# A two-layer "or" block's first matmul, Wo1, recast as seven products over halves of the batch (1 core)

## The diff under test

Wo1 gets the seven-product scheme as well, over quadrants of the weights and halves of the batch: with two halves of the 2048-row contraction it becomes 14 entries of four quarters, and each matmul has 256 columns, not 512. One PSUM bank then holds two output tiles. All pieces of Wo1's weights go through four slots of split weights, two of them in the unused half columns of XO; P1, P2, Q7 and Q3 load 16 pieces, and Q5, Q6, Q7 and P4 add 16 more with accumulating transfers. VectorE makes eight sums of operands and six combinations of products. The two fields of the pair are transposed earlier (quarters 95 to 109, before 95 to 119), and the gather of the rows in no pair is interleaved with the accumulating transfers. The diff, cut to its core:

```diff
 P1, P2, Q5, Q6, Q7, P4, Q3 = range(7)
-ORDER = [(P1, P2, Q5, Q6, Q7, P4, Q3), (P1, P2, Q5, Q3, Q6, Q7, P4), (P1, P2, Q5, Q6, Q7, P4, Q3)]
+ORDER = [(P1, P2, Q5, Q6, Q7, P4, Q3), (P1, P2, Q5, Q3, Q6, Q7, P4), (P1, P2, Q5, Q6, Q7, P4, Q3),
+         (P1, P2, Q5, Q3, Q6, Q7, P4)]
 BANK_A, BANK_B = 4, 0
 IDLE_PRODUCTS, IDLE_BETWEEN = 36, 4
 
@@ -68,12 +72,13 @@
     return (m + 4) % 8
 
...
-STAGE_ENTRY = [0, 7, 14]
-
-STAGE_HALVES = [1, 1, 2]
-OZ, Z, TOP = 28, 32, 40
-ENTRIES = 42
-QUARTERS_OF = [4] * OZ + [8] * (Z - OZ) + [4] * (ENTRIES - Z)
+STAGE_ENTRY = [0, 7, 14, 28]
+
+STAGE_HALVES = [1, 1, 2, 2]
+FIRST_MATRIX = [0, 1, 2, 4]
+O, Z, TOP = 28, 42, 50
+ENTRIES = 52
...
 def raw_slot(n):
-    if n >= 2 * OZ:
-        return (n - 2 * OZ) % 7
+    if n >= 2 * Z:
+        return (n - 2 * Z + R_SLOT) % 7
     if n in R_PIECES:
         return R_SLOT + R_PIECES.index(n) % 3
     s, half = stage_of(n // 2), half_of(n // 2)
     if s == 0 and product_of(n // 2) in (Q6, P4):
         return 2 + n % 2
-    return 2 * (half if s == 2 else s) + n % 2
+    return 2 * (half if s >= 2 else s) + n % 2
+
+
+
+
+
+def w_slot(n):
+    return (2, 0, 1, 3)[n % 4] if 2 * O <= n < 2 * Z else n % 2
+
+
+def slot_free(n):
+    if n < 2:
+        return 0
+    if n in (2 * O, 2 * O + 3):
+        return FIRST[O - 1 if n == 2 * O else O]
+    return 2 * max(i for i in range(n) if w_slot(i) == w_slot(n)) + 2
+
+
+SPLIT_W = {n: slot_free(n) for n in range(2, PIECES)}
+
+SPLIT_W.update({79: 155, 80: 156, 81: 157})
 
 
 
 RAW_LOADED, W_SUMMED = {}, {}
 _loads, _sums = [0, 0, 16, 16, 0, 0, 0], [0] * 7
 for _n in range(PIECES):
-    _j, _slot = product_of(_n // 2) if _n < 2 * OZ else None, raw_slot(_n)
+    _j, _slot = product_of(_n // 2) if _n < 2 * Z else None, raw_slot(_n)
     if _j is None or _j in LOADED:
         _loads[_slot] += 16
     RAW_LOADED[_n] = _loads[_slot]
...
 KEPT = [{P1: "C11", P2: "C22", Q6: "C12", Q7: "C22"}, {P1: "C11", Q5: "C22", Q6: "C12"},
-        {P1: "C11", Q6: "C12", Q7: "C22"}]
+        {P1: "C11", Q6: "C12", Q7: "C22"}, {P1: "C11", Q5: "C22", Q6: "C12"}]
 
 COMBINED = [{P2: ("C11", 9, 10), Q7: ("C22", 2, 3), Q3: ("C12", 1, 1)},
             {P2: ("C11", 2, 3), Q6: ("C12", 2, 3), Q7: ("C22", 1, 2)},
-            {P2: ("C11", 2, 3), Q7: ("C22", 2, 3), Q3: ("C12", 1, 1)}]
+            {P2: ("C11", 2, 3), Q7: ("C22", 2, 3), Q3: ("C12", 1, 1)},
+            {P2: ("C11", 2, 3), Q6: ("C12", 3, 4), Q7: ("C22", 1, 2)}]
 S1, S3, S2, S4 = range(4)
...
+    (3, S1, 0): (115,), (3, S1, 1): (119,), (3, S3, 0): (122,), (3, S2, 0): (123,),
+    (3, S3, 1): (126,), (3, S4, 0): (127,), (3, S2, 1): (130,), (3, S4, 1): (131,),
...
-            5: (55, 56, 59, 60), 6: (95, 99, 103, 107), 7: (111, 112, 117, 119)}
+            5: (55, 56, 59, 60), 6: (95, 97, 99, 101), 7: (103, 105, 107, 109)}
...
+        def w_part(n, ws):
+
+            r = w_slot(n)
+            if r < 2:
+                return WO[:, r, ws, :].rearrange("p (j c) -> p j c", j=4)
+            return XO[:, 4 * (r - 2):4 * (r - 1), ws, 256:512]
+
+        def w_tile(n, ws, i, k):
+
+            r = w_slot(n)
+            if r < 2:
+                return WO_t[:, r, ws, i, k, :]
+            at = 256 + P * (k % 2)
+            return XO[:, 4 * (r - 2) + 2 * i + k // 2, ws, at:at + P]
+
+        def raw_chunks(n):
+            return WR[:, raw_slot(n), :].rearrange("p (j c) -> p j c", j=4)
 
...
+        def or_sum(j, half):
+
+            if j == Q5:
+                return XR[:, V_BUF + 1, 4 + 2 * half:6 + 2 * half, :].rearrange("p k (h b) -> p (k h) b", h=2)
+            k0, b = {Q7: (0, 1), Q6: (0, 0), Q3: (4, 0)}[j]
+            return XR[:, 6 + half, k0:k0 + 4, half_batch(b)]
...
+            if s == 3:
+                k = 2 * m + (4 if which in ("C12", "C22") else 0)
+                return XR[:, 3, k:k + 2, half_batch(1 if which in ("C21", "C22") else 0)]
...
-                             (59, 51), (55, 52), (60, 53), (61, 54), (62, 55)):
+                             (59, 51), (55, 52), (60, 53), (61, 54), (62, 55),
+                             (63, 60), (68, 61), (69, 62), (70, 63), (71, 68), (76, 69), (77, 70), (78, 71), (79, 76)):
                 load_after(n, split)
-            for n in range(63, PIECES - 1):
+            for n in range(2 * Z, PIECES - 1):
...
-            pool.wait_ge(x_lo, x_done(entry_of(2, Q3, 1), 1))
-
-            for f in range(F):
+            def add_pieces(j, half):
+                for h in range(2):
+                    add_piece(3, j, h, half)
...
+            for half in range(2):
+                add_pieces(Q5, half)
+            pool.wait_ge(x_lo, x_done(entry_of(2, Q3, 1), 1))
+            rest_rows(0)
+            for half in range(2):
+                add_pieces(Q6, half)
+            rest_rows(1)
+            add_pieces(Q7, 0)
+            add_pieces(P4, 0)
+            add_piece(3, Q7, 0, 1)
+            add_pieces(P4, 1)
+            add_piece(3, Q7, 1, 1)
+            for f in range(2, F):
+                rest_rows(f)
...
-                nc.scalar.activation(WO[:, n % 2, 0, :], WR[:, slot, :], ACT.Copy).then_inc(w_hi, 1)
+                    act.wait_ge(quarter, slot_free(n))
+                nc.scalar.activation(w_part(n, 0), raw_chunks(n), ACT.Copy).then_inc(w_hi, 1)
 
...
+                if O <= e < Z:
+
+                    to = XO[:, x_slot(e):x_slot(e) + 4, 0, half_batch(0)]
+                    nc.scalar.activation(to, source(e, 0, regs), ACT.Copy, scale=scale).then_inc(x_hi, 2)
+                    return
...
+            def activate_two(which, i, bank=None):
+
+                for m in range(2 * i, 2 * i + 2):
+                    to = place(3, which, i)[:, m % 2, :]
+                    nc.scalar.activation(to, to if bank is None else two_tiles(bank)[:, m % 2, :], FUNC[3],
+                                         bias=bias_of(3, which, m)).then_inc(c_out[which], 1)
...
+                if O <= e < Z:
+                    j, i = product_of(e), m // 2
+                    if not last_half(e) or m % 2 == 0 or j not in (*KEPT[3], P4):
+                        return
+                    act.wait_ge(quarter, t + 1)
+                    bank = (BANK_B if j == Q5 else BANK_A) + i
+                    if j == P4:
+                        activate_two("C21", i, bank)
+                        return
+                    if j == P1 and i == 0:
+
+                        act.wait_ge(pair_sums, KT)
+                    nc.scalar.activation(place(3, KEPT[3][j], i), two_tiles(bank), ACT.Copy).then_inc(kept, 1)
+                elif e < O:
...
-                V_.tensor_tensor(WO[:, n % 2, 1, :], WR[:, raw_slot(n), :], WO[:, n % 2, 0, :].bitcast(FP32),
-                                 ALU.subtract).then_inc(w_lo, 1)
+                V_.tensor_tensor(w_part(n, 1), raw_chunks(n), w_part(n, 0).bitcast(FP32), ALU.subtract)\
+                    .then_inc(w_lo, 1)
...
+            def combine_two(j, which, i):
+
+                dve.wait_ge(kept, kept_count(3, {"C11": P1, "C12": Q6, "C22": Q5}[which], i))
+                dve.wait_ge(quarter, FIRST[entry_of(3, j, 1)] + 2 * i + 2)
+                one = place(3, which, i)
+                two = two_tiles({"C11": 6, "C12": BANK_B, "C22": BANK_A}[which] + i)
+                if which == "C12":
+                    one, two = two, one
+                V_.tensor_tensor(place(3, which, i), one, two, ALU.add if which == "C11" else ALU.subtract)\
+                    .then_inc(dve_ev, 1)
...
-                        split_w(t // 2 + 1)
-                    for kk in range(2):
+                    for n, at in SPLIT_W.items():
+                        if at == t:
+                            split_w(n)
+                    for kk in range(1 if O <= e + 1 < Z else 2):
                         if m == split_at[kk] and 2 <= e + 1 < ENTRIES:
...
-            def product(bank, slot, i, x0, first, last, before_k=None, cols=slice(0, B)):
+            def product(to, n_w, i, x0, first, last, before_k=None, cols=slice(0, B)):
                 for k in range(4):
                     if before_k is not None:
                         before_k(k)
                     for n, (ws, xs) in enumerate(((0, 0), (0, 1), (1, 0))):
-                        mm = nc.tensor.matmul(PS[:, bank, cols], WO_t[:, slot, ws, i, k, :], XO[:, x0 + k, xs, cols],
+                        mm = nc.tensor.matmul(to, w_tile(n_w, ws, i, k), XO[:, x0 + k, xs, cols],
                                               start=first and k == 0 and n == 0, stop=last and k == 3 and n == 2,
                                               skip_group_check=True)
...
-            def or_free(m):
-                if m < 4:
-                    pe.wait_ge(c_out["C21"], 8 + m + 1)
+            def or_bank_ready(j, i):
+
+                if j == P1:
+                    pe.wait_ge(c_out["C21"], 8 + i + 1)
+                elif j == P2:
+                    pe.wait_ge(c_out["C21"], 8 + 2 + i + 1)
+                elif j == Q5:
```

(138 more changed lines are left out.)

44 lines of the change are left out of this document (16 added, 28 removed).

## What the kernel has to compute

```
B = 512 rows; 8 fields of 1024 columns, gathered from 8 tables by ids
x_not = iv[:, not_idx]                                    # 2 fields
t     = tanh(relu(x_not @ Wn1 + bn1) @ Wn2 + bn2)         # replaces those 2 fields in iv
def pair_fuse(pairs, W1, b1, W2, b2):                     # W1 is 2048 x 1024, W2 is 1024 x 1024
    v = concat(iv[:, pairs[:, 0]], iv[:, pairs[:, 1]])    # 2048 columns
    return relu(v @ W1 + b1) @ W2 + b2
z = (pair_fuse(and_pairs, Wa1, ba1, Wa2, ba2).sum(1)      # 2 pairs
     + pair_fuse(or_pairs, Wo1, bo1, Wo2, bo2).sum(1)     # 1 pair
     + iv[:, fields in no pair].sum(1)) / count
h = relu(concat(z, dense_ctx) @ W_top1 + b_top1)
h = relu(h @ W_top2 + b_top2)
y = h @ W_top3                                            # 512 x 1, float32
```

## Baseline

| what | before |
|---|---|
| median of 3 runs | 546.56 us (543.07 to 556.92) |
| profiled execution: its own time | 547.58 us |
| profiled execution: its span | 545.8 us |
| mean granted TensorE clock in the span | 0.991 |
| TensorE matmul busy | 532.3 us (98%), 2410 matmuls |
| VectorE busy | 357.9 us (66%) |
| ScalarE busy | 248.6 us (46%) |
| GpSimd busy | 225.3 us (41%) |
| chain that ended last: TensorE's share | 93% |

### Profiler output for the unedited kernel

The page is one execution under the profiler, slowest core; times in us unless marked ns, Lnnn a source line. Parts: engine busy times, 40 slices in busy tenths (PEclk is TensorE's granted clock), DMA queues, the critical chain, the costliest instruction groups (busy, mean ns, idle before and its releaser), DMA issues.

```text
span 545.8 us, 6239 instructions
## 1 busy us (share of the span) xinstructions
PE 532.3 (98%) x2410; PEld 442.4 (81%) x2410; DVE 357.9 (66%) x371; ACT 248.6 (46%) x301; POOL 225.3 (41%) x176
## 2 busy tenths in 40 slices
PE   7799999999999999999996999999999999999998
PEld 7698888888888888888885888888888888888885
DVE  6368899999974967887554678742332874245832
ACT  3376575747375544443544444323243432142343
POOL 5518878896257270230573017888740000000000
PEclk9889999999999999999998999999999999999999
DMA  7927885575965773591596325742797232331000
GB/s 238 349 81 156 163 245 177 186 183 128 198 168 170 118 176 96 85 156 29 127 242 210 112 91 174 241 114 81 165 245 207 78 117 77 116 92 40 0 1 0
DMA packets 38608, 76.86 MB, mean 141 GB/s; under 512 B 6865, under 2 KB 7121, under 8 KB 38578
## 3 DMA queue, kind: packets, MB, share of 16 engines
q0 software_dynamic: 18624, 38.83, 32.6%
q1 hardware_dynamic: 19522, 37.51, 21.5%
q10 hardware_dynamic: 432, 0.11, 0.1%
HBM read 86.90 MB, written 0.00 MB: 159 GB/s over the span
## 4 chain that ended last, share of the span: by engine, by line
PE 93%; issue 2%; DMA 2%; DVE 1%; POOL 1%; ACT 0%; DVEq 0%; ACTq 0%
PE PS L1077 90%; DMA XR<-table,rows 1%; PE PS L1255 1%; PE PS L1104 1%; POOL XR L477 1%; PE PS L1227 1%; DVE WO L806 0%; DMA XR<-ints 0%; DVE XR L902 0%; PE PS L1262 0%; DVE XO L885 0%; ACT WO L598 0%; PE PS L1085 0%; ACT XR L748 0%; DVE XR L977 0%
## 5 line engine op out<-in xcount | busy, mean ns | idle before, releaser
L1077 PE MATMUL PS<-XO,WO 128*128 128x512 f32 (+1 forms) x2256 | 508.0, 387 | 7.7 <-DVE WO L806 4.5
L1077 PEld LDWEIGHTS PS<-XO,WO 128*128 128x128 f32 x2256 | 419.7, 189 | 93.7 <-DVE WO L806 4.9
L598 ACT ACTIVATE WO<-WR 128x1024 fp32r<-128x1024 f32 x93 | 98.6, 1060 | 244.6 <-PE PS L1077 222.7
L806 DVE TENSOR_TENSOR WO<-WR,WO 128x1024 fp32r<-128x1024 f32 x93 | 113.8, 1224 | 144.1 <-ACT WO L598 130.8
L488 POOL DMA_INDIRECT XR<-table,rows x96 | 119.8, 1248 | 67.9 <-DVE XR L902 33.6
L628 ACT ACTIVATE XO<-XR 128x1024 fp32r<-128x1024 f32 (+1 forms) x76 | 79.2, 1045 | 3.0 <-DVE XR L954 3.0
L510 POOL DMA_DIRECT2D WR<-weights x30 | 37.5, 1639 | 89.5 <-DVE WO L806 43.6
L885 DVE TENSOR_TENSOR XO<-XR,XO 128x1024 fp32r<-128x1024 f32 x60 | 73.2, 1222 | 1.0 <-ACT XO L628 1.0
L574 POOL DMA_INDIRECT XR<-table,rows_rest x32 | 53.1, 1658 | 14.0 <-issue 9.2
L902 DVE STREAM_TRANSPOSE XR<-XR 128x1024 f32<-128x1024 f32 x26 | 56.1, 2159 | 0.0
L954 DVE TENSOR_TENSOR XR<-XR 128x1024 f32<-128x1024 f32 (+1 forms) x32 | 38.7, 1220 | 0.0
(11 more groups left out here) (73 smaller groups left out, 117.7 us busy)
## 6 DMA issues: line engine op xcount, KB each, us to landing
WR<-weights SPq DMA_DIRECT2D x71, 512.0 KB
WR<-weights POOLq DMA_DIRECT2D x30, 512.0 KB, 7.8
XR<-table,rows POOLq DMA_INDIRECT x110, 4.6
XR<-table,rows_rest POOLq DMA_INDIRECT x32
XR<-dense_t SPq DMA_DIRECT2D x3, 32.0 KB, 2.9
XR<-w_dense SPq DMA_DIRECT2D x3, 32.0 KB, 3.1
XR<-ints SPq DMA_DIRECT2D x1, 84.0 KB, 2.2
XR<-identity ACTq DMA_DIRECT2D x1, 64.0 KB, 3.1
```

The lines of the kernel that those rows point to most:

```text
L598: nc.scalar.activation(WO[:, n % 2, 0, :], WR[:, slot, :], ACT.Copy).then_inc(w_hi, 1)
L806: V_.tensor_tensor(WO[:, n % 2, 1, :], WR[:, raw_slot(n), :], WO[:, n % 2, 0, :].bitcast(FP32), ALU.subtract).then_inc(w_lo, 1)
L1077: mm = nc.tensor.matmul(PS[:, bank, cols], WO_t[:, slot, ws, i, k, :], XO[:, x0 + k, xs, cols], start=first and k == 0 and n == 0, stop=la ...
```

## Measured

Run time went up by 1.7%.

| what | before | after |
|---|---|---|
| median of 10 runs | 549.94 us (543.07 to 556.92) | 557.42 us (553.58 to 563.20) |
| ratio to before, 95% interval | | 1.0171 [1.0113, 1.0230] |
| profiled execution: its own time, its span | 547.58 us, 545.8 us | 564.57 us, 562.8 us |
| Wo1 in the trace | 86.9 us (384 x 0.226) | 95.1 us (344.38 to 439.46) |

The kernel became slower, by 1.7% (6 to 13 us by the interval). The ratio leaves out runs that lie over 1.5% above the fastest of their kernel; by the medians of all ten it would be 1.014. The forecast was 544.7 us in a range of 538 to 555 us, on the faster side.

The account below looks back on a forecast made before the run. TensorE was taken to bound the kernel where the change acts. From 546.6 us, less 4.9 us for matmuls, plus 3 us of waits, came 544.7 us, range 538 to 555 us; within 2% had chance 0.80.

Parts of the forecast that it names:

- the matmuls give back 4.9 us: Wo1: old matmuls 86.9 us, new ones 82.0 us, so 4.9 us saved, with 0 and 7 us as ends.
- what bounds the stage: Wo1: TensorE busy for all of the 86 us at full clock, VectorE for 36 us and ScalarE for 30 us.
- the price of a matmul: Wo1: a 256-column matmul estimated at 0.122 us, against 0.226 us for a 512-column one.
- the engines keep pace: Wo1: VectorE's low parts, sums and combinations take 65 us in the 82, a load that can be borne.
- the 3 us for waits: Wo1: 3 us of waits at the late-loaded last piece of Q7 and at the joints.
- the addition at the 7.8 us: Last piece of Q7: loaded late, after another split; its addition takes 7.8 us to land.
- about 75 was forecast: Queues: 16 loads at 1.6 us, 16 additions at 2.4 us, rest rows 10 us; some falls before the stage.
- The slower ending that was forecast: Wo1: transfers fall behind, TensorE idles a few microseconds at most Q7 and P4 pieces; kernel 559 us; slower by over 2% 0.16.
- an earlier stretch: Before the change: VectorE busy for 54.9 of 60 us and TensorE never paused, so the added load can be borne.

## Review

### Why the prediction was wrong

The prediction said: the matmuls give back 4.9 us, waits take 3 us, the kernel becomes about 2 us faster. It became 1.7% slower (ratio 1.0171, interval 1.0113 to 1.0230).

- **Right: what bounds the stage, and the price of a matmul.** The narrow matmul was put at 0.122 us; 48 of them ran in 5.76 us, 0.120 each. Without waits Wo1 would take 80.6 us, 6.3 less than before. The Trainium skill, page "TensorE: Matmul & The Clock Gate", section "Back-to-back issue gap", gives 262 cycles for an isolated matmul of 256 columns at the full clock, by which I estimate 0.109 us; the trace shows 0.120 in a row of them, and the measurement decides.
- **Right: the engines keep pace.** VectorE was forecast busy for 65 us and was for 65.5. With the additions taken out, VectorE and ScalarE had as much to do, and Wo1 fell from 95.1 to 83.9 us. They are not what stopped TensorE.
- **Wrong: the 3 us for waits.** This is the step that failed: the waits at Q7's last piece and at the joints between pieces were put at 3 us. In the profiled execution TensorE's gaps in Wo1 came to 8.9 us, and with the slow clock after them and the small losses at joints to 14.5 us (95.1 - 80.6). This turned a gain of 6 us into a loss: Wo1 took 95.1 us in place of 86.9, and the medians lie 7.5 us apart.
- **The main cause is that the weights of Q7 come late.** Q7 is the sixth of the seven products. Each of its four pieces must be loaded into a slot that the split of an earlier piece frees, and then have a second block added to it, before it can be split itself. With the four additions of Q7 left out and the other twelve kept, the ratio was 1.0000 (0.9947 to 1.0053) and Wo1 took 85.9 us, with no gap left at Q7 and P4; without all sixteen it was 0.9987 and 83.9 us. Traffic as a whole is not the cause: with the twelve additions the DMA engines were still busy for 0.83 of the window from 340 to 420 us (0.92 in the changed kernel, 0.42 without all sixteen).
- **What the forecast left out of that chain.** It named the chain, but priced the addition at the 7.8 us that it took before and the load at no latency at all: 1.6 us was its share of all engines' time. In the changed kernel the load of Q7's last piece took 8.6 us and its addition 9.9, and the addition of the third piece took 14.8. The chain is plainest with three splits moved later: 10.5 us for the last piece's load and 8.4 for its addition, 21.2 us in all up to TensorE's next matmul, while TensorE with its narrow matmuls came for the piece after 15.1 us and stood for 6.1. What stretched the transfers is open: the third piece's addition was one of seven, four of them for P4, that GpSimd issued within 13 us, and leaving out those of P4 alone was not tried.
- **The queues were somewhat fuller than estimated.** The sixteen additions were put at 2.4 us of all engines' time each; by the page's shares (40.2% of 562.8 us less 32.6% of 545.8 us) it was 3.0. The DMA engines had 81 us of work in Wo1 (0.85 of 95.0), where about 75 was forecast; the share was 0.66 before and 0.44 without the additions. With the gathered rest rows moved behind the additions the ratio was 1.0101 (1.0052 to 1.0151) and Wo1 took 89.7 us; as this interval overlaps that of the changed kernel, a part for the rest rows is not shown. By the Trainium skill, page "DMA: Bandwidth & Descriptors", section "Anatomy of one DMA — SWDGE (gpsimd) path", half a megabyte is an estimated 3.2 us (2.0 fixed, the rest by bytes); the median of 9.3 us for an addition here disagrees, and such an estimate would have hidden the chain.
- **Why a late transfer reaches TensorE.** ScalarE works in order. In the second half of P2, the second product, it was held for 6.1 us at a split, the split of the next operand stood behind it, and TensorE lost 3.1 us for want of that operand. The Trainium skill, page "TensorE: Matmul & The Clock Gate", section "Architectural detail: the array is 16× 32×32, not 1× 128×128", calls the queues of ScalarE and VectorE strictly first in, first out; the trace agrees, as the operand's split ran at 363.14 us, behind the held one of 361.70. This gap is not Q7's: with Q7's additions left out 2.4 us of it stayed. At Q7's first piece ScalarE's copy of Q6 stood in the same way behind a split that was held for 5.4 us, and TensorE lost 3.4. But order is not the root: with three splits moved behind that work both gaps went and one of 6.1 us appeared, and the ratio stayed at 1.0146.
- **The slower ending that was forecast came in part.** It was: late additions hold splits, TensorE idles at most pieces of Q7 and P4, Wo1 takes some 98 us and the kernel 559. Wo1 took 95.1 us and the kernel 557.4. But the longer gaps were three, at one piece each of P2, Q7 and P4, and 0.16 was the chance of a kernel slower by over 2%, where it was 1.7%. The evidence against this ending, an earlier stretch with VectorE at 54.9 of 60 us and no pause, says nothing of transfers.
- **Open: the earlier transposes.** The forecast counted nothing for them. In the profiled execution VectorE waited 6.5 us for a gather at one of them and TensorE lost 2.8 us just before Wo1. With the last two transposes moved by two quarters that gap went, and one of 2.7 us came at the start of Wo1; the ratio was 1.0032 (0.9980 to 1.0083), while the medians of all runs lay 1.0% apart. But the gap went as well in the two runs with the rest rows or three splits moved, whose edits act only inside Wo1. So the stall comes and goes with the transposes in the same place, and what they cost is not settled.

### What to carry to other kernels

When the work between two uses of a buffer shrinks (here from 5.4 to 2.9 us for a piece of weights), follow each buffer through its whole cycle of release, load, addition and conversion, with the latency to landing of each, and set it against the time in which the consumer comes round. A share of the queues' time (85% full, so it fits) does not show that cycle. Of the accumulating transfers here mainly those mattered whose target must itself be loaded late; the other twelve, onto data that lay ready, cost some 2.0 us (Wo1 at 85.9 less 83.9, one profiled execution of each).

### What the runs showed of the hardware

With the queues fuller, additions of the same size landed later: the median went from 7.8 to 9.3 us and the longest from 10.9 to 14.8. In Wo1 alone the median was 9.9 us and the shortest 9.3, three times the 3.0 us that an addition took of all engines' time. GpSimd's issue of one gather, 0.95 us as a rule, took 4.0 us twice and 2.8 us once in the stretch just before Wo1; these are lines of its timeline in the kernel after:

```profile
314.49 4.00 POOL L552 DMA_INDIRECT XR<-table,rows  x1 [14.06 <-DVE XR L1011]
318.79 0.95 POOL L552 DMA_INDIRECT XR<-table,rows  x1 [0.31 <-issue]
320.04 3.97 POOL L552 DMA_INDIRECT XR<-table,rows  x1 [0.30 <-issue]
...
325.57 2.79 POOL L552 DMA_INDIRECT XR<-table,rows  x1 [0.30 <-issue]
```

The 7.9 us more in these three issues are about the 6.5 us for which VectorE then waited at the transpose. With three splits moved two of these issues took 3.3 and 2.8 us and VectorE waited 3.7; with the rest rows moved none took over 1.6 and it did not wait. Why they were slow was not tried.
